# Expert gates with the token rows stationary and the weights streamed from a register address

### What does this kernel compute?

```python
gate0 = jnp.einsum('bld,ehd->bleh', x, gating_w[:, 0])   # h: 256, d: 128
gate1 = jnp.einsum('bld,ehd->bleh', x, gating_w[:, 1])
act = jax.nn.gelu(gate0) * gate1
out = jnp.einsum('bleh,ehd,ble->bld', act, linear_w, combine)
```

### Which lines change?

The gate product is turned round: the slot's rows `XST` are stationary, and the 512 gate columns stream from `EXP` at the register's address in one matmul. The copy to `WG` on VectorE is gone. The gated rows now have the rows on the partitions, so TensorE transposes them in two blocks (`turn`), ScalarE copies the result to `AVT`, and the down product uses that. The rows are transposed two slots ahead and the down product runs two slots behind; `XST` has four buffers. TensorE reads the offset into its register just before the gates.

```diff
-        WG = [sb(f"WG{i}", [P, GW]) for i in range(2)]
+        AVT = [sb(f"AVT{i}", [P, HID]) for i in range(2)]
...
 # TensorE
-                    pe.wait_ge(wg_ready, b + s + 1)
-                    for c in range(GW // P):
-                        ins = pe.matmul(HPS[r % 2][:, c * P:(c + 1) * P], WG[r % 2][:, c * P:(c + 1) * P],
-                                        XST[r % 2][:, :], start=True, stop=True)
-                    ins.then_inc(h_done, 1)
+                    pe.load(offsets[r % RING], WOFI[0:1, bass.ds(s, 1)])
+                    pe.wait_ge(xst_ready, b + s + 1)
+                    need(pe, av_ready, b + s - 1)
+                    pe.matmul(HPS[r % 2], XST[r % RING][:, :], weights(r, 0, GW), start=True, stop=True).then_inc(h_done, 1)
+
+                def turn(s, r):
+                    pe.wait_ge(av_ready, b + s + 1)
+                    need(pe, avt_ready, b + s - 1)
+                    for c in range(2):
+                        ins = pe.transpose(ATP[r % 2][:, c * P:(c + 1) * P], AV[r % 2][:, c * P:(c + 1) * P], IDN)
+                    ins.then_inc(at_done, 1)
...
                 def step(i, r):
-                        transpose_in(s + 1, (r + 1) % XRING, i + (r + 1) // XRING)
+                        transpose_in(s + LAG, (r + LAG) % XRING, i + (r + LAG) // XRING)
                     gates(s, r)
-                        down(s - 1, (r - 1) % XRING)
-                    load_offset(s, r)
+                        down(s - 2, (r - 2) % XRING)
+                        turn(s - 1, (r - 1) % XRING)
...
 # ScalarE
+                def turned(s, r):
+                    act.wait_ge(at_done, b + s + 1)
+                    need(act, y_done, b + s - 1)
+                    act.copy(AVT[r % 2][:, :], ATP[r % 2]).then_inc(avt_ready, 1)
...
                 def step(s, r):
-                        rows(s + 1, r + 1)
+                        rows(s + LAG, r + LAG)
                     gelu(s, r)
+                        turned(s - 1, r - 1)
...
 # VectorE
-                    dve.tensor_copy(WG[r % 2][:, :], EXP[:, bass.ds(o, GW)]).then_inc(wg_ready, 1)
...
-                            gate(s + 1, r + 1)
-                        result(s, r, i)
-                            gate_columns(s + 3, r + 3)
+                        gate(s, r)
+                            result(s - LAG, (r - LAG) % XRING, i if r >= LAG else i - 1)
```

More of the change, by code:

```diff
@@ L45 @@
 RING = 4
+LAG = 2
 XRING = 2 * RING
@@ L172, in macaron @@
         XS = sb("XS", [P, XRING, D + 1])
-        XST = [sb(f"XST{i}", [P, P]) for i in range(2)]
+        XST = [sb(f"XST{i}", [P, P]) for i in range(RING)]
         GA = [sb(f"GA{i}", [P, HID]) for i in range(2)]
         AV = [sb(f"AV{i}", [P, HID]) for i in range(2)]
-        WG = [sb(f"WG{i}", [P, GW]) for i in range(2)]
+        AVT = [sb(f"AVT{i}", [P, HID]) for i in range(2)]
         YO = sb("YO", [P, XRING, D])
@@ L184, in macaron @@
         XTP = [PS[:, 2 + i, 0:P] for i in range(2)]
+        ATP = [PS[:, 4 + i, 0:HID] for i in range(2)]
         YPS = [PS[:, 6 + i, 0:D] for i in range(2)]
@@ L209, in macaron @@
         xt_done, xst_ready, h_done = sem("xt_done"), sem("xst_ready"), sem("h_done")
-        gelu_done, av_ready, wg_ready = sem("gelu_done"), sem("av_ready"), sem("wg_ready")
+        gelu_done, av_ready, at_done, avt_ready = sem("gelu_done"), sem("av_ready"), sem("at_done"), sem("avt_ready")
         y_done, yo_ready = sem("y_done"), sem("yo_ready")
@@ L499, in transpose_in @@
                     pe.wait_ge(xs_in[r], 16 * (rounds + 1 + SLOTS // XRING * ph))
+                    need(pe, xst_ready, b + s - 1)
                     pe.transpose(XTP[r % 2], XS[:, r, 0:D], IDN).then_inc(xt_done, 1)
[L503 to L509, removed]
-                    pe.wait_ge(wg_ready, b + s + 1)
-                    for c in range(GW // P):
-                        ins = pe.matmul(HPS[r % 2][:, c * P:(c + 1) * P], WG[r % 2][:, c * P:(c + 1) * P],
-                                        XST[r % 2][:, :], start=True, stop=True)
-                    ins.then_inc(h_done, 1)
@@ L516, in down, with weights @@
[L516 to L521, removed]
+                def weights(r, first, n):
                     o = nc.s_assert_within(pe.snap(offsets[r % RING]), min_val=0, max_val=(E - 1) * EW,
                                            skip_runtime_bounds_check_because=BOUNDED)
-                    for c in range(2):
-                        ins = pe.matmul(YPS[r % 2], AV[r % 2][:, c * P:(c + 1) * P],
-                                        EXP[:, bass.ds(o + (GW + c * D), D)], start=(c == 0), stop=(c == 1))
+                    return EXP[:, bass.ds(o + first, n)]
@@ new lines, in gates @@
+                def gates(s, r):
+                    pe.load(offsets[r % RING], WOFI[0:1, bass.ds(s, 1)])
[5 more added lines that the diff above has]
+                    need(pe, avt_ready, b + s - 1)
+                    for c in range(2):
+                        ins = pe.transpose(ATP[r % 2][:, c * P:(c + 1) * P], AV[r % 2][:, c * P:(c + 1) * P], IDN)
+                    ins.then_inc(at_done, 1)
@@ L528, in down @@
+                def down(s, r):
+                    pe.wait_ge(avt_ready, b + s + 1)
+                    need(pe, yo_ready, b + s - 1)
+                    for c in range(2):
+                        ins = pe.matmul(YPS[r % 2], AVT[r % 2][:, c * P:(c + 1) * P], weights(r, GW + c * D, D),
+                                        start=(c == 0), stop=(c == 1))
                     ins.then_inc(y_done, 1)
@@ L532, in step @@
                     s = i * XRING + r
-                    last = isinstance(s, int) and s == SLOTS - 1
-                    if not last:
-                        transpose_in(s + 1, (r + 1) % XRING, i + (r + 1) // XRING)
+                    fixed = isinstance(s, int)
+                    if not (fixed and s + LAG >= SLOTS):
+                        transpose_in(s + LAG, (r + LAG) % XRING, i + (r + LAG) // XRING)
                     gates(s, r)
-                    if not (isinstance(s, int) and s == 0):
-                        down(s - 1, (r - 1) % XRING)
-                    load_offset(s, r)
-                    if last:
-                        down(s, r)
-                transpose_in(0, 0, 0)
+                    if not (fixed and s < 2):
+                        down(s - 2, (r - 2) % XRING)
+                    if not (fixed and s < 1):
+                        turn(s - 1, (r - 1) % XRING)
+                for s in range(LAG):
+                    transpose_in(s, s, 0)
                 for r in range(XRING):
@@ L550, in ffn @@
                     step(SLOTS // XRING - 1, r)
+                down(SLOTS - 2, (SLOTS - 2) % XRING)
+                turn(SLOTS - 1, (SLOTS - 1) % XRING)
+                down(SLOTS - 1, (SLOTS - 1) % XRING)
             def strip(a):
@@ L778, in rows @@
                     act.wait_ge(xt_done, b + s + 1)
-                    need(act, h_done, b + s - 1)
-                    act.copy(XST[r % 2][:, :], XTP[r % 2]).then_inc(xst_ready, 1)
+                    need(act, h_done, b + s - RING + 1)
+                    act.copy(XST[r % RING][:, :], XTP[r % 2]).then_inc(xst_ready, 1)
                 def gelu(s, r):
@@ L785, in gelu @@
                     act.activation(GA[r % 2][:, :], HPS[r % 2][:, 0:HID], ACT.Gelu_apprx_tanh).then_inc(gelu_done, 1)
+                def turned(s, r):
+                    act.wait_ge(at_done, b + s + 1)
+                    need(act, y_done, b + s - 1)
+                    act.copy(AVT[r % 2][:, :], ATP[r % 2]).then_inc(avt_ready, 1)
                 def step(s, r):
-                    if not (isinstance(s, int) and s == SLOTS - 1):
-                        rows(s + 1, r + 1)
+                    fixed = isinstance(s, int)
+                    if not (fixed and s + LAG >= SLOTS):
+                        rows(s + LAG, r + LAG)
                     gelu(s, r)
+                    if not (fixed and s < 1):
+                        turned(s - 1, r - 1)
                 act.activation(TINY[:, :], BQ[:, :], ACT.Gelu_apprx_tanh).then_inc(act_step, 1)
-                rows(0, 0)
+                for s in range(LAG):
+                    rows(s, s)
                 for s in range(RING):
@@ L801, in ffn @@
                     step(s, s % RING)
+                turned(SLOTS - 1, SLOTS - 1)
             def spread_values(s):
@@ L887, in _ @@
             step = Steps(dve, dve_step)
-            offsets = [dve.alloc_register(f"columns_offset{r}") for r in range(RING)]
             def row_stats(g, bst):
@@ L1017, in gate @@
                     dve.wait_ge(gelu_done, b + s + 1)
-                    need(dve, y_done, b + s - 1)
+                    need(dve, at_done, b + s - 1)
                     dve.tensor_tensor(AV[r % 2][:, :], HPS[r % 2][:, HID:GW], GA[r % 2][:, :], ALU.mult)\
                         .then_inc(av_ready, 1)
[L1023 to L1028, removed]
```

(17 more changed lines are left out.)

### What did one profiled run look like?

How to read it: one execution, slowest core, us unless ns; L and a number is a source line. 1 busy time by engine, 2 the same in 40 slices (tenths; PEclk the granted TensorE clock), 3 DMA queues, 4 the chain that set the end, 5 groups by cost and what they waited for, 6 DMA issues and landing times.

```text
span 784.0 us, 22475 instructions
## 1 busy us (share of the span) xinstructions
PE 543.6 (69%) x8018; PEld 483.3 (62%) x8019; DVE 443.3 (57%) x1524; ACT 237.9 (30%) x576; POOL 376.2 (48%) x439
## 2 busy tenths in 40 slices
PE   1614015999989178997878887978774188998950
PEld 1513015898889066886767676767653088998940
DVE  6715162665556536767675757664624455665647
ACT  1101101333333223553424353432322033333313
POOL 8765565555445231324444444452514735554540
PEclk9999999999999659999999898998975589999985
DMA  9311121222222211111121211111100222222229
GB/s 292 115 51 38 44 65 51 79 79 79 67 64 71 68 44 46 37 47 53 33 60 33 59 33 33 33 34 33 39 15 19 73 63 74 77 75 66 78 85 279
DMA packets 62858, 52.64 MB, mean 67 GB/s; under 512 B 9152, under 2 KB 56000, under 8 KB 62656
## 3 DMA queue, kind: packets, MB, share of 16 engines
q1 hardware_dynamic: 54080, 33.68, 16.3%
q0 software_dynamic: 8704, 17.91, 6.8%
HBM read 24.67 MB, written 21.64 MB: 59 GB/s over the span
## 4 chain that ended last, share of the span: by engine, by line
PE 57%; DVE 20%; issue 8%; another core or an unknown queue 4%; POOL 3%; DMA 3%; SPq 2%; ACT 1%; DVEq 1%; POOLq 0%; ACTq 0%
PE PS L512 18%; PE PS L526 9%; PE PS L580 4%; PE PS L713 4%; PE PS L574 4%; DVE X L1074 3%; DVE MB L1102 3%; PE PS L570 3%; POOL xs_rows L373 3%; PE PS L716 3%; PE PS L501 3%; PE PS L665 2%; DVE BT L956 2%; PE PS L659 1%
## 5 line engine op out<-in xcount | busy, mean ns | idle before, releaser
L389 POOL DMA_INDIRECT ys_rows<-YO,XS x144 | 138.6, 963 | 125.6 <-DVE YO L1036 62.8
L512 PE MATMUL PS<-XST,WG 128*128 128x128 f32 x1152 | 165.5, 289 | 5.4 <-DVE WG L1029 5.0
L512 PEld LDWEIGHTS PS<-XST,WG 128*128 128x128 f32 x1152 | 146.6, 199 | 12.4 <-ACT XST L780 5.8
L373 POOL DMA_INDIRECT xs_rows<-XN,IDX x128 | 125.8, 983 | 53.5 <-issue 34.5
L1020 DVE TENSOR_TENSOR AV<-PS,GA 128x256 f32<-128x256 f32 x144 | 61.1, 424 | 111.2 <-ACT GA L785 77.5
L1102 DVE TENSOR_REDUCE MB<-PS 128x8 f32<-128x1024 f32 x64 | 78.0, 1218 | 50.8 <-PE PS L570 42.0
L526 PE MATMUL PS<-EXP,AV 128*128 x576 | 92.0, 284 | 11.3 <-DVE AV L1020 11.2
L574 PE MATMUL PS<-QM,K 32*128 32x128 f32 x1024 | 83.4, 307 | 13.0 <-DVE MB L1102 13.0
L785 ACT ACTIVATE GA<-PS 128x256 f32<-128x256 f32 x144 | 55.3, 384 | 115.2 <-PE PS L512 80.8
L526 PEld LDWEIGHTS PS<-EXP,AV 128*128 128x128 f32 x576 | 78.3, 197 | 13.5 <-issue 13.3
L574 PEld LDWEIGHTS PS<-QM,K 32*128 32x128 f32 x1024 | 70.8, 208 | 20.0 <-issue 20.0
(11 more groups left out here) (140 smaller groups left out, 799.9 us busy)
## 6 DMA issues: line engine op xcount, KB each, us to landing
XS<-xs_rows SPq DMA_DIRECT2D x144, 64.5 KB
VM<-VM SPq DMA_DIRECT2D x32, 160.0 KB, 2.6
YG<-ys_rows SPq DMA_DIRECT2D x16, 256.0 KB, 3.2
XN<-ys_rows SPq DMA_DIRECT2D x16, 256.0 KB, 5.3
EXP<-experts SPq DMA_DIRECT2D x1, 3072.0 KB, 11.4
ys_rows<-YO,XS POOLq DMA_INDIRECT x144
X<-x SPq DMA_DIRECT2D x4, 512.0 KB, 6.2
xs_rows<-XN,IDX POOLq DMA_INDIRECT x128
```

The lines of the kernel that those rows point to most:

```text
L373: pool.indirect_dma_start(xs, bass.IndirectOffsetOnAxis(ap=IDX[:, place, c, i:i + 1], axis=0), XN[:, c, place, i, :], None).then_inc(scatt ...
L389: pool.indirect_dma_start(ys, bass.IndirectOffsetOnAxis(ap=XS[:, r, D:D + 1].bitcast(U32), axis=0), YO[:, r, :], None).then_inc(ys_out[r], 16)
L512: ins = pe.matmul(HPS[r % 2][:, c * P:(c + 1) * P], WG[r % 2][:, c * P:(c + 1) * P], XST[r % 2][:, :], start=True, stop=True)
```

### How long did it take before?

| | |
|---|---|
| median of three | 780.74 us (779.59 to 791.36) |
| profiled execution: its own time, and the span of its records | 786.15 us, 784.0 us |
| busy: PE, DVE, ACT, POOL | 543.6, 443.3, 237.9, 376.2 us |
| mean granted TensorE clock | 0.898 of full |
| chain that ended last: gates (L512), down product (L526), slot transpose (L501) | 18%, 9%, 3% of the span |

### What was expected?

The prediction took TensorE to bound both expert stages (busy 241.3 of 268.6 us). It summed 780.7 + 24 for longer TensorE work - 27 given back by the lag = 778 us, between 762 and 798.

### Faster or slower?

Change in run time: +7.4%.

The changed kernel took 840.34 us (median of ten, 837.28 to 842.87) against 784.0 us for the kernel before beside it: a ratio of 1.074, 95% interval 1.070 to 1.079. It is slower by 7%. Chips differ by about a per cent (the kernel before took 783.4 us on the chip of the first four experiments and 792.4 on that of the last), so what follows is compared by ratios to the kernel before on the same chip.

A forecast was written before the change was run, and what follows sets the result against it.

The forecast's parts named there:

- longer work on TensorE: Both expert stages: wide gate product and two added transposes lengthen the undisturbed slot by 0.17 us, 24 us in all.
- given back by the longer lag: Expert stages: two slots between gates and down product hide most of 34 us lost to ScalarE coming late; 27 us back.
- the rest stays: The ends of the stages and TensorE's own loop turn were to stay as before; no time added or removed.
- undisturbed slot: TensorE in the expert stages: a slot that nothing disturbs goes from about 1.54 us to about 1.71 us.
- The gates: TensorE's gate product in a slot: two passes of 512 columns cost about 0.83 us instead of 0.89.
- the two transposes: Transposes of the gated rows added on TensorE in each slot: 0.11 to 0.13 us each.
- the two terms: Expert stages: 24 us added by longer TensorE work against 27 us regained through the longer lag.
- ScalarE's late loop turns: Expert stages: a GELU starts late as ScalarE's loop turns; about 1.9 us lost in eight slots, 34 us in all.
- The rival named: Expert stages: ScalarE's third task keeps late turns on the path, added transposes count fully; about 800 us; slower by over 2%: 0.26.
- the register load run hidden behind TensorE's queue: Ahead of the gates: the register load should run while TensorE still works on its queue; no time was counted.
- the ends of the stages: Start and finish of both expert stages: to stay as before, with no time added or removed.

The follow-up runs named there:

- the first four experiments: Twelve buffers in the changed kernel, 789.3 us; twelve in the kernel before, 782.5; register load a step earlier in the changed kernel, 826.16; load earlier plus twelve buffers, 787.33.
- the last: Changed kernel, still eight buffers, with row transposes put back to one slot ahead and the down product still two behind: 795.65 us, ratio 1.0067.

### Why was the prediction wrong?

**The main cause.** The time went into the ring of eight row buffers: a slot took 2.11 to 2.14 us instead of 1.77 to 1.78, 51 us over both stages, because TensorE waited for a buffer's next rows. The change transposes a slot's rows two slots ahead (before: one) and forms its result two slots later (before: one). That leaves four steps, not six, in which a result must be scattered to DRAM and the buffer reloaded, and this way round takes about 8.5 us: 2.13 us a slot, where TensorE could do 1.63 to 1.73. With twelve buffers for rows and results in place of eight, and loops of twelve slots with them, the changed kernel took 789.3 us, not 840.3, while the kernel before gained nothing from them (782.5 against 783.4). With eight buffers, loops of eight and only the row transposes put back to one slot ahead, it took 1.007 times the kernel before; that leaves the hold of the row buffers as the cause.

**The step that failed.** The forecast of 778 us set 24 us for longer work on TensorE against 27 us given back by the longer lag, and said that the rest stays. It counted the lag as pure slack and put the wait for a row buffer at nothing, without a reason; that wait cost about 51 us. It asked which engine would be waited for, and not how long a buffer is held: a lag of one step at each end lengthens the hold by two steps of a ring whose size the diff leaves alone. The code before the change would have shown it: the load into `XS` waits for the scatter of eight slots earlier. The trace before gave only a hint: SyncE waited 13.6 us of 100 for scatters, but that cost nothing there, since twelve buffers did not make the kernel before faster. Of the Trainium skill, the page "Perfetto Trace Analysis", under "Optimization Strategy", says that the same gap, repeating for a stretch of the kernel on the engine that should be saturated, can mean that the on-chip memory has no room for the next tile, by the number of buffers or the size of the tiles. The trace of the changed kernel agrees: TensorE's idle time, which recurred about every second slot, fell from 12.6 to 2.5 us in 100 with twelve buffers.

**What the forecast had right.** TensorE's added work was sized well. Its undisturbed slot was forecast at 1.71 us; slots 5 to 7, which no buffer held up, started 1.63 and 1.73 us apart, against 1.54 before; with twelve buffers most gate products started 1.68 to 1.75 us apart. The gates were put at 0.83 us and took 0.86 to 0.96; the two transposes at 0.22 to 0.26 and took 0.21. What the lag gives back was also about as said: with twelve buffers a slot took 1.76 to 1.77 us on average, as before (1.77 to 1.78), although its undisturbed work is 0.1 to 0.2 us longer. So the two terms about cancel, once the ring allows it. That the part regained is ScalarE's late loop turns was only argued; no run isolated them.

**The rival named** was about 800 us, with ScalarE's third task keeping its loop turns on the path. The side was right and the mechanism was not: over the whole run TensorE's down product was held by that copy for 1.1 us, and with twelve buffers and the third task left as it was, the kernel took 789.3 us.

**Smaller points.** The forecast let the register load run hidden behind TensorE's queue. That holds while the queue is full: with twelve buffers, moving the load a step earlier changed nothing clear (787.3 against 789.3 us). With eight, the row transpose waits for its rows, the queue runs empty, and the load then stands open between transpose and gates: 0.72 us from one to the other instead of 0.11. Moved earlier, it brought the kernel from 840.3 to 826.2 us. It made the wait dearer but was not its cause. And the ends of the stages did not stay: with the deeper pipeline the first result comes 3.3 us later in the first stage and, counted from the first row transpose, 3.2 us later in the second. With twelve buffers it is 3.2 and 2.2 us, together about as much as the 0.7% that remains; that this is where the 0.7% goes is not shown by a run of its own.

### What carries over to other kernels?

A deeper software pipeline, in which more slots are under way at once, must be paid for in every ring of buffers that spans it. For each ring, count the steps from the last use of a buffer to its next first use, and compare steps times the new step time with the latency of the way round (here the result's scatter and the rows' reload, 8.5 us with the compute). An engine's idle time can carry the name of something near, here a register load or ScalarE's copy, when the queue ran dry a step earlier for another reason; look for the first slot at which the pace breaks, here the ninth in a ring of eight.

### What did the runs show of the hardware?

A scatter of 64 KB, from 128 partitions, was in the chain for 2.23 us, counted from the start of GpSimd's issuing instruction, and the reload of 64.5 KB for 1.68 us; for rows that TensorE handles in 1.7 us these two alone exceed two slots. The Trainium skill, "DMA: Bandwidth & Descriptors", under "Anatomy of one DMA — SWDGE (gpsimd) path", gives a fixed cost of about 2.0 us for a transfer issued that way, most of it the wait until the last byte is confirmed in the target memory. The 2.23 us agree with about that; no row here splits them.

A wide matmul in a dense queue and one behind an empty queue differ in the records: 1.02 us for the gates' two in the first case, 1.12 in the second, with 0.86 and 0.96 us until the next matmul starts. With eight buffers TensorE's busy time was 87.43 us for 46.8 slots (421 instructions at nine a slot), 1.87 us each, and with twelve 97.54 us for 56.1 slots (505 instructions), 1.74 us each. So the busy time of the same work grew by 0.13 us a slot where the queue ran empty, and the idle time of 12.6 us in 100 understates the loss.
